# A score product moved ahead of the row-maximum products, and two ScalarE copies swapped

**Profiler page.** How to read it: one execution, slowest core, us unless ns; L and a number is a source line. 1 busy time by engine, 2 the same in 40 slices (tenths; PEclk the granted TensorE clock), 3 DMA queues, 4 the chain that set the end, 5 groups by cost and what they waited for, 6 DMA issues and landing times.

```text
span 801.0 us, 12802 instructions
## 1 busy us (share of the span) xinstructions
PE 776.7 (97%) x4774; PEld 306.6 (38%) x4774; DVE 682.9 (85%) x810; ACT 608.1 (76%) x1196; POOL 138.3 (17%) x257
## 2 busy tenths in 40 slices
PE   8889999999999999999999999999999999999987
PEld 4453333333333333334433333334433333333443
DVE  8869999999999899897799899897799989899236
ACT  5438888888888788786688788786688878788752
POOL 5561111000001112013011112004011111104012
PEclk9999999999999999999999999999999999999998
DMA  9624400000002000010001000020001000010020
GB/s 348 243 70 124 134 21 21 20 21 20 20 21 58 15 18 17 20 73 21 20 26 56 19 20 21 20 74 21 12 23 50 28 14 14 14 46 35 13 61 14
DMA packets 16995, 37.78 MB, mean 47 GB/s; under 512 B 3486, under 2 KB 3870, under 8 KB 15774
## 3 DMA queue, kind: packets, MB, share of 16 engines
q1 hardware_dynamic: 16502, 35.85, 13.3%
q10 hardware_dynamic: 432, 1.13, 0.4%
HBM read 23.47 MB, written 13.62 MB: 46 GB/s over the span
## 4 chain that ended last, share of the span: by engine, by line
PE 82%; DVE 13%; issue 1%; POOL 1%; ACT 1%; DMA 1%; DVEq 0%; ACTq 0%; POOLq 0%
PE EB L660 29%; PE XB L686 28%; PE MB L639 16%; DVE TOPS L1229 8%; PE EB L620 2%; PE EB L726 2%; PE EB L671 1%; PE MB L739 1%; PE EB L512 1%; PE XB L561 1%; POOL MBC L1460 1%; DMA XG<-x 1%; DVE XG L1391 1%; DVE PR L1186 1%; DVE QP L1242 0%
## 5 line engine op out<-in xcount | busy, mean ns | idle before, releaser
L1229 DVE TENSOR_REDUCE TOPS<-MB 128x2 f32<-128x1024 f32 x512 | 605.1, 1220 | 79.5 <-PE MB L639 77.2
L1030 ACT ACTIVATE PR<-EB 128x512 f32<-128x512 f32 x1024 | 535.0, 601 | 101.4 <-PE EB L660 98.1
L686 PE MATMUL XB<-PR,VV 128*16 128x512 f32 x2048 | 269.2, 597 | 0.7 <-ACT PR L1030 0.7
L660 PE MATMUL EB<-QP,KR 36*128 36x512 f32 x768 | 234.7, 477 | 0.5 <-ACT PR L1030 0.3
L660 PEld LDWEIGHTS EB<-QP,KR 36*128 36x128 f32 x768 | 100.1, 183 | 189.1 <-ACT PR L1030 179.4
L639 PE MATMUL MB<-KR,QP 33*128 33x512 f32 x768 | 142.4, 431 | 2.5 <-DVE TOPS L1229 1.9
L1475 POOL TENSOR_TENSOR SHIFT<-NEGMAX,ZERO 128x8 bf16<-128x8 f32 x32 | 7.4, 232 | 577.1 <-DVE NEGMAX L1236 577.1
L639 PEld LDWEIGHTS MB<-KR,QP 33*128 33x128 f32 x768 | 72.6, 185 | 50.7 <-DVE TOPS L1229 48.7
L660 PE MATMUL EB<-QP,K 36*128 36x512 f32 x256 | 78.8, 473 | 0.0
L660 PEld LDWEIGHTS EB<-QP,K 36*128 36x128 f32 x256 | 34.7, 184 | 65.2 <-ACT PR L1030 63.7
L686 PEld LDWEIGHTS XB<-PR,VV 128*16 128x16 f32 x2048 | 33.4, 94 | 63.5 <-ACT PR L1030 40.5
(11 more groups left out here) (187 smaller groups left out, 366.9 us busy)
## 6 DMA issues: line engine op xcount, KB each, us to landing
attn_sums<-AS SPq DMA_DIRECT2D x31, 256.0 KB
QP<-q_parts SPq DMA_DIRECT2D x124, 32.0 KB
KR<-k_parts SPq DMA_DIRECT2D x24, 128.0 KB
MBC<-masks SPq DMA_DIRECT2D x3, 1024.0 KB, 4.8
EARLY<-rope SPq DMA_DIRECT2D x4, 512.0 KB, 9.1
EARLY<-w_up SPq DMA_DIRECT2D x1, 2048.0 KB, 13.7
EARLY<-w_down SPq DMA_DIRECT2D x1, 2048.0 KB, 18.6
k_parts<-PART SPq DMA_DIRECT2D x4, 512.0 KB, 4.4
```

The source lines that it names most:

```text
L660: nc.tensor.matmul(bank, keys(v % NP)[at, tile * P:(tile + 1) * P], QP[at, v % NP, :], start=True, stop=True).then_inc(ring_full, 1)
L686: mm = nc.tensor.matmul(XB[32 * j:32 * j + VW, :], VV[:, q, 2 * s + e, col:col + VW], PR[:, s % 2, j, :], start=(s == 0), stop=(s == STEPS ...
L1030: nc.scalar.activation(PR[:, s % 2, j, :], bank, ACT.Exp, scale=SCALE).then_inc(ring_taken, 1)
L1229: nc.vector.tensor_reduce(TOPS[:, w % 2, :, t, n], MB[:, 2 * (f % 2):2 * (f % 2) + 2, :], AX.X, ALU.max).then_inc(max_taken, 1)
```

**Timings so far.**

| what | value |
|---|---|
| median of 3 runs | 802.98 us (802.57 to 803.06) |
| the profiled execution's own time | 802.89 us, span 801.0 us |
| TensorE (PE) busy | 776.7 us, 97% |
| VectorE (DVE) busy | 682.9 us, 85% |
| ScalarE (ACT) busy | 608.1 us, 76% |
| chain that ended last | PE 82%, DVE 13% |
| mean granted TensorE clock | 0.994 of full |
| an ordinary step in the timeline, from score 3 of the step before to the next one | 428.00 to 430.59, 2.59 us |
| the step after it, which holds a shift, from the shift to the next step's first score | 430.59 to 433.75, 3.16 us |
| filler products (L620) in the run | 55, 388 ns median |

**Reference program.**

```python
def _L0_attn_ref(x, Wq, bq, Wk, bk, Wv, bv, Wo, bo):       # x: (1, 2048, 128), 16 heads of 8
    q = (x @ Wq.T + bq).reshape(B, N, H, d).transpose(0, 2, 1, 3)
    ...
    q, k = _rope(q, k)
    scores = jnp.einsum('bhnd,bhmd->bhnm', q, k) / jnp.sqrt(jnp.asarray(d, x.dtype))
    attn = jax.nn.softmax(scores, axis=-1)
    out = jnp.einsum('bhnm,bhmd->bhnd', attn, v)
    ...
    return out @ Wo.T + bo

h = _layernorm(x, axis=-1) * (1 + ca) + sa
x = x + ga * _L0_attn_ref(h, ...)
h = _layernorm(x, axis=-1) * (1 + cb) + sb
x = x + gb * _L0_ffn_ref(h, ...)       # 8 experts, the two best of each token, two linear maps each
```

**Modification.** Score 1 of each step, which was issued behind the two fills, is issued before them. The filler product that followed the fills in each step with an item other than `y` is dropped, and the two fillers of the two steps without fills stand before score 1 as they did. In ScalarE's program before the loop, `picked(4)`, the copy of the fourth chunk of keys, stands before `hi(5)`, a rounding copy, instead of behind it. `bank_free` waits until the bank's former contents have been copied out; for a shift it waits for both copies.

```diff
                 if (v, s) != (0, 0):
                     score(*step_before(v, s), 3)
                 score(v, s, 0)
+                if f >= FILLS * UNITS and v < UNITS - 1:
+                    keep_clock(bank_free(("score", v, s, 1)), 2)
+                score(v, s, 1)
                 if f < FILLS * UNITS:
                     fill(f)
                     fill(f + 1)
-                if item_at(v, s) and item_at(v, s)[0] != "y":
-                    keep_clock(bank_free(("score", v, s, 1)), 1)
                 if v == UNITS - 1:
                     last_experts(s)
-                elif f >= FILLS * UNITS:
-                    keep_clock(bank_free(("score", v, s, 1)), 2)
-                for j in range(1, 3):
-                    score(v, s, j)
+                score(v, s, 2)
                 if (v, s) != (0, 0):
                     weigh(*step_before(v, s))
...
             add_bias(5)
+            picked(4)
             hi(5)
-            picked(4)
             add_bias(6)
```

**Forecast.** TensorE was taken to set the pace, in ordinary steps in a loop with ScalarE. The terms were 803 + 9 + 2.5 - 3, some 811 us, less 2 us: 809 us, range 799 to 816.

**After the run.** New time over old: 1.096, so slower.

The changed kernel took 900.84 us in the median of four executions (880.08, 881.31, 920.36 and 963.22); the kernel before took 802.8 us beside it (802.57 to 803.06). Over the two executions that lost least to TensorE's clock, 880.08 and 881.31 us, the ratio is 1.096 (95% interval 1.093 to 1.099). The profiled execution took 880.08 us, its span 878.2 us at a mean granted clock of 0.896; the executions of 920.36 and 963.22 us ran at 0.836 and 0.779. The kernel before ran at 0.994.

What follows compares the result with a forecast made beforehand.

Steps and rivals of the forecast that it cites:

- ordinary steps keep their 2.59 us: Loop steps without an item: score 2 still waits for score 3's exponential of the step before, so 2.59 us stays.
- TensorE stands still for 0.65 us in a shift step: Shift steps: score 1, now ahead of the fills, waits some 0.65 us for the copies out of its bank.
- a cost of 0.3 us a unit: Each of 31 shift steps: 0.3 us more after the dropped filler's return, about 9 us in all.
- the dropped filler: Shift steps: leaving out the filler product was to give back about 0.3 us.
- slack to catch up: VectorE in shift steps: it gets its fills later too, but was said to have some slack; no size given.
- The 12 items `wo`, `xt`, `lg` and `mt`: Steps with other items, one copy to wait for: about 0.2 us more each, 2.5 us in all.
- Halves of TensorE's rows that alternate without a break: TensorE's row halves, now alternating without a break: with the last unit, 2 us taken off the sum.
- the prediction's way to a faster kernel: Some 200 steps: VectorE's releases to value products 0.05 us shorter, 10 us; with the start's 3 us, 799 us; faster 0.21.
- The 3 us gained at the start: Before the loop: with the key copy first, fill 12 no longer waits 3.81 us; 3 us gained.

**Why the prediction was wrong.**

The main cause of the measured time is TensorE's clock, which the prediction did not have in its sum at all. It added up waits at the rate of the kernel before, whose mean granted clock was 0.994, and came to 809 us. In the profiled execution of the changed kernel TensorE ran at half rate from 68 to 242 us, a unit took 33.2 us instead of 22.1, and that spell is 58 of the 77 us that the span grew. The clock fell 2 us behind a stretch of 0.84 us in which TensorE stood for VectorE. Of the other three executions one lost as much (881.31 us) and two lost more, at mean clocks of 0.836 and 0.779. That the kernel would get slower was forecast, but for a few microseconds of waiting; most of what was measured comes from a term that the prediction did not have.

What lets the clock fall was shown, for the larger part, by taking it away. With filler products in the new waits in front of score 1, and with the VectorE stall at 65 us removed, the changed kernel took 825.5 to 849.8 us in five executions, median 829.5; with only one of the two, executions up to 940 and 970 us remained. So TensorE's idle stretches of 0.8 to 1.2 us are the larger part of the cause, the ones that the order itself made in item steps and the one that it made by shifting VectorE against GpSimd. Filling the waits added work for TensorE as well as taking idle time away, and no run separates the two. The rest stays open: four falls in profiled executions of the new order came behind the eight products of an `lg` step, which are 8 columns wide, with TensorE busy without a gap in the 2 us before. One of them, from 336 to 391 us, was in the kernel with both the waits filled and the stall removed. The kernel before kept its clock at 1.00 in its three `lg` steps.

The new order with a filler kept behind the fills and without the swap took 1015 to 1083 us, so the falls need neither the dropped fillers nor the swap. (Those fillers waited for another bank, so this is not the order by itself.) Dropping the fillers alone in the old order took 801 to 849 us, so in that order it is a smaller cause of its own; in the new order no run separates it.

Step by step:

- That ordinary steps keep their 2.59 us was right. They took 2.58 us at full clock, still held by the exponential of the step's first score.
- That TensorE stands still for 0.65 us in a shift step was seen rightly, and measured 0.82 us: VectorE's copy, which the prediction left at its old time, ended 1.50 us into the step instead of 1.28. The wait was taken for a cost of 0.3 us a unit, net of the dropped filler. At full clock a unit cost 0.67 us more. Of that the shift step took 0.38 us (3.54 against 3.16 us), and the step behind it the rest (2.90 against 2.59 us), since VectorE had stood 0.89 us for its fills and then held TensorE up; the prediction gave VectorE slack to catch up. The dropped filler gave back nearly nothing: without it, the old order's unit was 0.05 us shorter, not 0.3, so it had stood in time that something else set.
- The 12 items `wo`, `xt`, `lg` and `mt` were to cost 2.5 us more. No such cost shows: the units that hold them grew by 0.61 to 0.70 us at full clock, the units with a shift alone by 0.65 to 0.76.
- Halves of TensorE's rows that alternate without a break were to give 2 us back, together with the last unit, and 10 us in the prediction's way to a faster kernel: no unit of the loop was shorter than before. (The 799 us of that way take off both the 2 and the 10 us; with the 10 us alone its terms add up to 801.5.)
- The 3 us gained at the start were right. The first unit's maxima were split 2.95 us earlier, and with the swap alone the median went from 802.96 to 799.82 us (ratio 0.998, with an interval of 0.9957 to 1.0003 that just includes no change).

With all of this put right and the clock as before, the sum is 803 - 3 + 31 x 0.67, about 821 us, an estimate. The fastest execution with the waits filled and the stall removed took 825.5 us, at a mean clock of 0.995. With 821 us the prediction would have missed its range, which ended at 816 us, by 5 us; the clock made that 64 us and more.

The warning stood in the code: the fillers that the change drops are products with no use but to keep TensorE computing. The prediction read them as 0.3 us of work each.

**What to carry to other kernels.**

Before a product is moved ahead of others, ask what TensorE has to do while it waits: work that stood in front of a wait hid it, and idle time of under a microsecond can cost 50 us and more if the clock falls behind it. Treat products that only keep TensorE busy as a part of the schedule, and put them into the wait itself: with two or three in each wait no fall came behind a shift step in two profiled executions, with one behind the fills, all five falls of the loop came there. When a kernel's time scatters from execution to execution, read the granted clock in the slices first, and then the microseconds ahead of each fall.

**What the runs showed of the hardware.**

The granted clock was at either of two levels, 1.00 and 0.50, with values between only in windows that hold a change. The Trainium skill, page "TensorE: Matmul & The Clock Gate", section "Part 1: The HAM clock gate", says the same of the levels, 2.4 and 1.2 GHz, and these traces agree. The same section of the Trainium skill says that the gate goes by how busy TensorE has been recently. These traces agree only in part: falls came behind idle stretches of 0.8 to 1.2 us, but also, behind four `lg` steps, with TensorE busy without a gap, and at half rate it was 99% busy.

The falls are chancy: the old order with a stall put in, 0.72 us in its profiled execution, took 802 to 806 us in nine executions and 899 us in one. The order's shift waits of 0.8 us came 24 more times in the changed kernel's profiled execution, from 242 us on, without a fall.

Most half-rate spells in the loop did not end soon, though TensorE went on working: in the changed kernel five whole units passed so, with TensorE 99% busy. Where the loop's long spells ended, TensorE was never in an ordinary step: in five profiled executions it had begun the four bf16 shift products (242, 239, 250, 180 and 106 us), and elsewhere it was at the experts', the transposing or the output projection's products, at the fillers in a shift step's wait, or behind the two fillers of a step at the loop's end. Why these bring the clock back at one time and not at another, no run here separates.

A VectorE operation of 0.22 us took 1.19 us when a GpSimd product had started 0.17 us ahead of it, and 0.22 us when it started 0.05 us ahead of the product. A shift of VectorE's work by 0.2 us was enough to turn the one into the other.
